# A two-layer graph network with experts: later weight loads, neighbour sums moved into the edge loop, a table stored by tiles

## The diff under test

SyncE waits for all ten fetches of the first expert layer's results before it issues the four weight loads. The five neighbour sums become a function that is called between the first batches of the edge loop on TensorE and VectorE (two after batch 0, one each after batches 1, 2 and 3); the queries move from batch 3 to 4 on TensorE and from 4 to 5 on VectorE. TensorE has one branch where it had two. `btab` is stored by five DMAs, one a tile, each behind its own tile's product.

```diff
+            for k in range(2):
+                sp.wait_ge(y_got[k], 80)
             for s in range(2):
                 sp.dma_start(ew[s][0], w1v[s]).then_inc(ew1_loaded[s], 16)
                 sp.dma_start(ew[s][1], w2v[s]).then_inc(ew2_loaded[s], 16)
...
-            pool.wait_ge(btab_stored, 16)
+            pool.wait_ge(btab_stored, 16 * NT)
...
             cproduct(m)
-            pe.wait_ge(c_out, 7)
-            for t in range(NT):
-                if t >= 2:
-                    pe.wait_ge(c_out, 7 + t - 1)
+            def neighbour_sums(t):
+                pe.wait_ge(c_out, 7 if t < 2 else 7 + t - 1)
                 for s in range(NT):
                     m = pe.matmul(ps[0:TP, t % 2, 0:2 * DB], adjT[:, s, t * TP:(t + 1) * TP], bas[:, s, :],
                                   start=(s == 0), stop=(s == NT - 1))
                 cproduct(m)
-            pe.wait_ge(c_out, 12)
...
             with pe.If(slow > 0):
+                for t in range(NT):
+                    neighbour_sums(t)
                 attend_queries()
...
-            pe.wait_ge(p_out, 2)
-            slow = pe.value_load(loose[0:1, 0:1], min_val=0, max_val=E)
-            with pe.If(slow > 0):
...
             with pe.Else():
+                nc_[0] = products
                 pe.wait_ge(split_ready, 1)
                 for b in range(NMB):
                     messages(b)
                     if b >= 2:
                         turn_runs(b - 2)
-                    if b == 3:
+                    if b == 0:
+                        neighbour_sums(0)
+                        neighbour_sums(1)
+                    if 1 <= b < NT - 1:
+                        neighbour_sums(b + 1)
+                    if b == 4:
                         attend_queries()
...
-            act.wait_ge(c_out, 5)
-            act.dma_start(node_major(btab.ap()), bas[:, :, 0:DB]).then_inc(btab_stored, 16)
+            for t in range(NT):
+                act.wait_ge(c_out, t + 1)
+                act.dma_start(btab.ap()[t * TP:(t + 1) * TP, :], bas[:, t, 0:DB]).then_inc(btab_stored, 16)
...
-            for t in range(NT):
+            def neighbour_sums(t):
                 dve.wait_ge(c_mm, 7 + t)
-
                 mark(v.tensor_scalar(agg[:, t, 0:DB], ps[0:TP, t % 2, DB:2 * DB], dinv[:, t:t + 1], None,
                                      ALU.mult))
                 v.tensor_copy(agg[:, t, DB:2 * DB], ps[0:TP, t % 2, 0:DB]).then_inc(c_out, 1)
...
-            dve.wait_ge(c_out, 12)
...
                     running_max(b)
                     if b and b % 4 == 0 and b // 4 + 1 < NSET:
                         one_hot(b // 4 + 1)
-                    if b == 4:
+                    if b == 0:
+                        neighbour_sums(0)
+                        neighbour_sums(1)
+                    if 1 <= b < NT - 1:
+                        neighbour_sums(b + 1)
+                    if b == 5:
+                        dve.wait_ge(c_out, 12)
                         queries()
```

More of the change, by code:

```diff
@@ L1204, in attend_queries @@
                 pe.wait_ge(ld_lw, 48)
+                pe.wait_ge(c_out, 12)
                 for j in range(KD):
@@ L1279, in _ @@
             slow = pe.value_load(loose[0:1, 0:1], min_val=0, max_val=E)
+            products = nc_[0]
             with pe.If(slow > 0):
+                for t in range(NT):
+                    neighbour_sums(t)
                 attend_queries()
@@ L2391, in _ @@
             done(tt(ya[:, :, :], ya[:, :, :], everywhere, ALU.subtract))
-            dve.wait_ge(btab_stored, 16)
+            dve.wait_ge(btab_stored, 16 * NT)
             tt(yb[:, :, :], ya[:, :, :], ya[:, :, :], ALU.mult).then_inc(c_out, 2)
```

## The computation

```python
x = x + _L0_ffn_ref(_layernorm(x), ...)          # top 2 of 8 experts
xn = _layernorm(x)
# _L1_gnn_ref
bases = xn @ W_bases                              # 625 x 128
comb  = xn @ W_comb + b_comb
msg   = bases[src]
agg_sym = segment_sum(msg * sym_w[:, None], dst)  # "neighbour sums"
agg_sum = segment_sum(msg, dst)
agg_max = segment_max(msg, dst)                   # edge by edge
h = einsum('nhk,nkf->nhf', comb, [agg_sym, agg_sum, agg_max]) + conv_bias
...                                               # graph norm, relu
x = x + _L1_gnn_ref(xn, ...) + _L1_mix_ref(xn, ...)   # attention with softmaxed keys
x = x + _L1_ffn_ref(_layernorm(x), ...)          # top 2 of 64 experts
```

## Where the time went without the edit

| What | Value |
|---|---|
| median of 3 runs | 1010.34 us |
| profiled execution, its own time | 1008.6 us |
| its span in the trace | 1006.6 us |
| PE busy | 719.1 us (71%) |
| DVE busy | 481.3 us (48%) |
| ACT busy | 161.2 us (16%) |
| POOL busy | 197.0 us (20%) |
| chain that ended last | PE 49%, DVE 21%, DMA 13%, issue 4%, POOL 3% |
| mean granted TensorE clock | 0.859 |

### Profiler output for the unedited kernel

How to read it: one execution, slowest core, us unless ns; L and a number is a source line. 1 busy time by engine, 2 the same in 40 slices (tenths; PEclk the granted TensorE clock), 3 DMA queues, 4 the chain that set the end, 5 groups by cost and what they waited for, 6 DMA issues and landing times.

```text
span 1006.6 us, 13483 instructions
## 1 busy us (share of the span) xinstructions
PE 719.1 (71%) x4944; PEld 532.5 (53%) x4944; DVE 481.3 (48%) x1144; ACT 161.2 (16%) x355; POOL 197.0 (20%) x211
## 2 busy tenths in 40 slices
PE   2468757979979549999736988877034597888980
PEld 1355646868868448998634555534023354444440
DVE  7437888665562531111442457598465422222231
ACT  0301211124111003322000121111000021111110
POOL 3000000000000012221505445470200233323213
PEclk9988877999989659999567999889655599999995
DMA  3430100000000057996811445564160299999932
GB/s 110 96 125 1 49 1 2 1 2 1 2 1 3 25 183 264 326 326 212 236 41 51 127 122 149 142 172 123 37 251 25 73 348 411 410 411 409 410 122 74
DMA packets 84499, 147.74 MB, mean 147 GB/s; under 512 B 10961, under 2 KB 57641, under 8 KB 84428
## 3 DMA queue, kind: packets, MB, share of 16 engines
q1 hardware_dynamic: 58438, 84.97, 24.9%
q0 software_dynamic: 18336, 55.09, 16.3%
q10 hardware_dynamic: 7654, 6.75, 2.0%
HBM read 127.45 MB, written 19.31 MB: 146 GB/s over the span
## 4 chain that ended last, share of the span: by engine, by line
PE 49%; DVE 21%; DMA 13%; issue 4%; POOL 3%; DVEq 1%; ACT 1%; POOLq 0%; SPq 0%; ACTq 0%
DMA big<-xn_rows,spots 11%; PE ps L1259 6%; PE ps L1115 5%; PE ps L1129 5%; PE ps L920 5%; DVE arena L1628 3%; PE ps L807 3%; PE ps L1370 3%; PE ps L966 3%; PE ps L1393 2%; DVE arena L2357 2%; DVE ya L1628 2%; PE ps L931 2%; PE ps L906 2%; DVE big L1904 2%
## 5 line engine op out<-in xcount | busy, mean ns | idle before, releaser
L658 POOL DMA_INDIRECT big<-xn_rows,spots x46 | 45.1, 981 | 451.2 <-DVE spots L2030 429.4
L966 PE MATMUL ps<-big 125*128 125x144 bf16 x825 | 94.2, 241 | 20.0 <-DVE big L1628 11.6
L1628 DVE TENSOR_TENSOR arena<-arena,ps 125x400 f32 x110 | 57.8, 525 | 89.4 <-PE ps L968 79.2
L966 PEld LDWEIGHTS ps<-big 125*128 125x128 bf16 x825 | 84.2, 107 | 25.8 <-DVE big L1628 14.4
L1259 PE MATMUL ps<-arena,early 125*128 125x512 bf16 (+1 forms) x315 | 77.0, 401 | 21.7 <-DVE arena L2357 16.3
L968 PE MATMUL ps<-big 125*128 125x64 bf16 x825 | 92.1, 204 | 0.0
L968 PEld LDWEIGHTS ps<-big 125*128 125x128 bf16 x825 | 81.7, 104 | 6.4 <-issue 4.2
L1628 DVE TENSOR_TENSOR big<-ps,b1cols 128x512 f32<-128x512 f32 x32 | 22.1, 691 | 118.0 <-PE ps L1379 118.0
L2357 DVE TENSOR_TENSOR_SCAN arena<-arena,ps 128x512 f32<-128x512 bf16 (+1 forms) x41 | 51.5, 1257 | 47.2 <-PE ps L1275 35.9
L1370 PE MATMUL ps<-arena,big 128*64 128x512 f32 x256 | 66.7, 645 | 0.0
L1259 PEld LDWEIGHTS ps<-arena,early 125*128 125x128 bf16 x315 | 31.0, 104 | 62.5 <-DVE arena L2357 19.6
(11 more groups left out here) (353 smaller groups left out, 1119.7 us busy)
## 6 DMA issues: line engine op xcount, KB each, us to landing
arena<-in_L_ffn_W_dram SPq DMA_DIRECT2D x53, 1024.0 KB, 9.6
arena<-in_L_ffn_W_dram POOLq DMA_DIRECT2D x39, 1024.0 KB, 13.5
rtab<-arena SPq DMA_DIRECT2D x40, 256.0 KB, 3.7
arena<-new_node SPq DMA_DIRECT2D x40, 128.0 KB, 3.3
ys<-big ACTq DMA_DIRECT2D x32, 128.0 KB, 7.1
arena<-src_list SPq DMA_DIRECT2D x20, 125.0 KB
arena<-in_L_mix_W_dram SPq DMA_DIRECT2D x2, 1024.0 KB, 7.2
fys<-big ACTq DMA_DIRECT2D x14, 128.0 KB, 3.6
```

The lines of the kernel that those rows point to most:

```text
L966: pe.matmul(psflat[:, at:at + K2 * WIN], ohs[:, s, u, t * TP:t * TP + 128], pieces[:, 0:K2 * WIN], start=first and t % 2 == 0, stop=False, ...
L1628: return v.tensor_tensor(out, p, q, op)
```

## A guess before measuring

The prediction took early batches as bound by TensorE, and the fetch, once freed, by VectorE's earlier work. It summed 6.3 us (fetch) and 6.9 us (19 - 10.8 - 1.3, loop) to 13.2 us, thus 997 us, range 992.5 to 1002.

## On the chip

The kernel now needs 1.4% less time.

The kernel after takes 996.61 us (median of 4 runs, 994.67 to 996.90), before 1010.38 us (4 runs, 1009.72 to 1012.81). The ratio is 0.9855, with a 95% interval of 0.9835 to 0.9876: 13.8 us faster. The profiled execution after took 996.9 us, with a span of 994.9 us (before 1006.6 us).

What follows compares the result with a forecast made beforehand.

Steps and rivals of the forecast that it cites:

- 6.9 us from the edge loop: Start of the edge loop: batch 0 19 us earlier, less 10.8 for sums and 1.3 for low clock, leaves 6.9 us.
- The fetch: VectorE's 6.32 us wait for yb: with weight loads held back, yb arrives by about 500 us, saving about 6.3 us.
- The late weights cost nothing: Weight loads: 4 MB at roughly 300 GB/s end before the table is stored; wanted only near 797 us.
- Batch 0 starts 19 us earlier: TensorE's loop start: branch passed while VectorE splits the bases, so batch 0 begins near 531 us, not 550.20.
- The sums cost 10.8 us in the loop: Neighbour sums on TensorE between early batches: five take 10.8 us at full clock and are not hidden.
- The low clock in batch 0: Batch 0 on TensorE now meets the low clock: about 6 us where it took 4.7, a charge of 1.3 us.
- Gaps filled: Early batches on TensorE: gaps that the sums fill shift the 6.9 us a little; no size given.
- The feared case: Early batches wait for each other, loop grows over 22 us, late weights delay the table: about 1014 us; slower 0.02.
- The table by tiles: Storing the table of bases by tiles moves almost nothing, as ScalarE's square root before it ended at 528 us.

## Afterwards

### Why the prediction was right

The prediction was 997 us, by 6.3 us from the fetches and 6.9 us from the edge loop; 996.61 us was measured. The main cause is two waits that left the chain. VectorE no longer stands for the fetched rows `yb`, which shared the DMA engines with 4 MB of the second expert layer's weights: 6.1 us by the traces, and with this wait alone added to the old kernel it took 1004.41 us (ratio 0.9931, 0.9915 to 0.9948). And TensorE no longer passes a branch, with its fetch of code, between the sums and the edge loop: it passes it while VectorE splits the bases into the bf16 parts that batch 0 needs. With the branch moved, but all sums still ahead of the loop, the stretch from the split to batch 8 fell from 48.46 to 42.33 us; the sums between batches took it to 38.89.

- **The fetch.** The prediction gave 6.3 us, the idle time before the addition of yb, with VectorE's own earlier work as the next limit at 500.04 us. Right: the addition of yb follows that of ya at once (6.1 us). The five fetches of yb landed 11.7 to 12.8 us after their issue before, and 3.8 to 4.3 us after it with the loads held back. This agrees with the Trainium skill, page "DMA: Bandwidth & Descriptors", section "Issuing engines are not separate DMA queues", by which transfers interleave on the same engines whichever engine issued them: the loads came from SyncE, the fetches from GpSimd.
- **The late weights cost nothing.** Issued from 500.15 to 501.61 us, they moved at some 410 GB/s and were through by about 513 us, ahead of the table's store at 523.5. Right.
- **Batch 0 starts 19 us earlier.** Right: it began 19.5 us behind the split before, and 0.06 us behind it after. That the branch can hide behind the split was taken from the 4.7 us of idle time without knowing what they were. With TensorE's branch left out of the old kernel the whole gap before batch 0, 5.33 us with the wait for VectorE's last copy, shrank to 0.64 us; with one branch for two it shrank by only 0.3 us. The DMA view shows a packet of instructions for TensorE in the gap with the branch, and none without it. The Trainium skill, page "Runtime: NRT & Kernel Launch", section "Instruction fetch mechanics", says that a taken branch with a target outside the present window has to fetch it by DMA first. The traces agree in kind, by that packet; no run here shows the window.
- **The sums cost 10.8 us in the loop.** Right: the first two took 4.48 us by the row and the others 2.32 each, all at the full clock; the rows overlap the work behind them a little, which from start to start leaves 2.16 for each of the three.
- **The low clock in batch 0.** Here the sum was off: the prediction charged 1.3 us, and batch 0 took 4.94 us where it had taken 4.71, so 0.2 us. The price of about 6 us for batch 0 was the term that failed: the granted clock was 0.55 up to 529.7 us, 3.4 us into the batch, and 1.00 from there. Before, batch 0 was slow too (granted clock 0.69 from 550.2 to 554.5 us) behind the 5.33 us of idle time at the branch; without TensorE's branch it ran at 1.00.
- **Gaps filled.** The prediction named them without a price. TensorE stood 0.88 and 0.67 us for VectorE's scans before batches 2 and 6; with sums between batches only 0.52 us before batch 1 is left. These 1.0 us, 1.1 from the clock term and 0.4 that the 19 us were too few make most of the difference between the loop's gain of 9.6 us and the 6.9 predicted. The waits before batches 2 and 6 in the kernel before:

```profile
556.23 3.41 PE L1259 MATMUL ps<-arena,early 125*128 125x512 bf16 x15 [0.88 <-DVE arena L2357]
...
570.39 3.41 PE L1259 MATMUL ps<-arena,early 125*128 125x512 bf16 x15 [0.67 <-DVE arena L2357]
```

- **What came off again.** The stretch from the addition of yb to the split grew by 1.3 us: the bases product took 6.79 us at a granted clock of 0.58, and 5.48 at 0.74 before. The wait for the fetches does not explain it: with the early weights kept it took 7.05 us, and 7.04 in the old kernel without TensorE's branch. Of eight traces, one for each kernel, only the one before and the one with one branch for two had the short product; the reason stays open. The rest of the loop and what follows up to the second expert layer gave back 0.7 us, which the scatter of the traces covers.

That the total was right within 0.4 us is partly luck, since errors cancelled: 2.7 us too little for the loop, against 0.2 us too much for the fetch and 2.0 us that came off ahead of the loop and behind batch 8 and were not foreseen. By the traces the stretches give 6.09 - 1.31 + 9.57 - 0.73 = 13.62 us; by the medians the gain is 13.8. This agreement is not proof to the tenth. From the first gather of the second expert layer to the end the same two traces took 214.7 us before and 216.4 after, and the first fetch of ya came 0.3 us later, so that their spans differ by only 11.7 us. In the eight traces that last stretch took 214.0 to 214.7 us in three (before, one branch for two, no branch on TensorE) and 216.2 to 216.9 in the five others; no run shows the reason.

The feared case, that late weights, gathers and sums would make the early batches wait for each other up to 1014 us, showed only as the 0.52 us before batch 1. The table by tiles played no part that the times show: with one store instead the kernel took 995.44 us (992.60 to 996.50). It stays open why the old kernel without TensorE's branch gained 7.7 us in its median (interval 5.3 to 10.1) but 5.1 us in its stretch of the trace; its sum over all stretches fell by only 4.2.

### What to carry to other kernels

Look at what is in flight while the last, latency-bound fetch of a stage runs: a bulk load whose data is wanted 280 us later should be issued behind it. Where an engine has to read a flag and jump, put the jump where the engine waits for another one in any case, not behind its last work; here one jump cost 4.7 us, and a second next to it at most 0.3. Work that is moved into a loop bound by the same engine is paid in full, and gains by the waits that it fills: here the sums still cost 10.8 us, and moving them between the batches gained 3.4, of which about 2 were waits and 1.2 a shorter time at the low clock.

### What the runs showed of the hardware

The taken branch around the long slow path held TensorE for 4.7 us: 5.33 us of idle time with it, 0.64 without. Behind the pause its granted clock was 0.69, and 1.00 without it, so that the 15 matmuls there took 4.71 us instead of 3.41. A second branch on the same value in front of it added only 0.2 to 0.3 us.

The four 1 MB loads stretched the last five fetches of 125 rows each from 3.8 to 4.3 us, from issue to landing, to 11.7 to 12.8 us. GpSimd's issuing did not slow down for it: each of the ten took it 1.2 to 1.5 us in both kernels.
